# Two stages of a graph network: products moved off TensorE, a spread turned into a transfer, norm steps for four groups

## The chip, the cores and the metric

The kernel runs on one core of a Trainium2 chip, as one program. The metric is the time of one execution on the device in microseconds. The core has TensorE (matrix products, with its weight loads shown apart as PEld), VectorE (DVE), ScalarE (ACT), GpSimd (POOL), SyncE (SP, which here only issues transfers) and 16 DMA engines that are fed by queues of SP, ACT and POOL.

## The reference, cut to what matters

Two layers over a graph of 100,000 nodes with 128 features and 50,000 edges, which come sorted by their destination. All of it is float32.

```python
def layer0(x):                                  # GIN
    agg = segment_sum(x[src], dst, N)
    h = ((1 + eps) * x + agg) @ W1.T + b1
    h = relu(gamma * (h - mean(h, 0)) * rsqrt(var(h, 0) + BN_EPS) + beta)
    return h @ W2.T + b2
x = layernorm(x + layer0(x))

def layer1(x):                                  # 8 heads of 16
    q, k, v = heads(x @ Wq + bq), heads(x @ Wk + bk), heads(x @ Wv + bv)
    e = heads(edge_attr @ We)
    logits = sum(q[dst] * (k[src] + e), -1) / sqrt(16)
    ex = exp(logits - segment_max(logits, dst, N)[dst])
    alpha = ex / segment_sum(ex, dst, N)[dst]
    conv = segment_sum(alpha * (v[src] + e), dst, N) + x @ Wskip + bskip
    h = ln(conv + x, g1, b1)
    return ln(gelu(h @ Wf1 + bf1) @ Wf2 + bf2 + h, g2, b2n)
return layernorm(x + layer1(x))
```

## The kernel before

The program is a row of stages, and all engines wait for each other between them: `layer0_sums` (to 1099 us; gathers and sums per edge, and the statistics of the batch norm), `nodes0` (1103 to 1835 us), `edges1` (1847 to 3238 us), `joins1`, and `nodes1` (3290 us to the end). Nodes go in groups of 512 rows (196 groups, four blocks of 128 rows each), edges in batches of 512 (98 batches, four blocks of 128). Within a stage every engine walks over the same index with a body of its own (`walk`): the first 16 rounds and the last ones are written out, and those between run in a hardware loop of eight rounds. The body takes several indices at once: `back(j, u, lag)` gives the group or batch that is `lag` rounds behind. Semaphores join the engines. Nothing else orders the work: each engine does what stands in its body, in that order.

`nodes0`, for one group. SP loads the rows `xs` and `ags`. VectorE makes `h = (1 + eps) x + agg` (L946). TensorE turns `h` into `turned` (L1014), ScalarE copies it to `hT` (L961), TensorE multiplies by W1 (L1022), ScalarE applies the batch norm and relu to give `rT` (L970). TensorE then adds three things in PSUM, into a bank of `y_p`: the bias b2 (L1044, a product of ones with three bf16 parts), x by the identity matrix (L1032), and `rT` with W2 (L1035). VectorE takes the statistics of `y_p` (L922). For pairs of groups, VectorE works through nine small steps of 128x8 elements (L929 to L937, and L902 to L913), between which ScalarE takes a square root (L990). ScalarE normalises three blocks of the group (L982) and VectorE the fourth (L894), both from `y_p`; ScalarE's queue stores the group to `x1` (L997). POOL gathers rows of `x1` by dst for each batch (L1422), as soon as the groups that a batch needs are stored, and writes them to `xd_rows` (L857). SP's loads into a slot of `xs` wait for `y_ready` of the group eight earlier (L869).

`edges1`, for one batch. POOL gathers the source rows (L332), SP loads `xd`, the edge attributes, the rows of two groups for the skip product, and the breaks between segments. TensorE's round, in this order: the logits of the batch two back are turned (L1334); the skip products of two groups (L1343, each behind a bias product, L1044); for the batch one back, the bias of q (L1044), q (L1355), k (L1358, L1359); for the batch two back, four transposes of a broadcast column that spread dst over the free axis into `wide` (L1369), and the maxima (L1371); twelve transposes of the new batch's rows (L1381 to L1383); for the batch two back again, the sums within the block: four products of `same` with `exv` (L1388, 128 columns, into `wide`) and four with `ex` (L1389, 8 columns, into `misc`); the transposes of the groups' x (L1400), and v (L1411, L1412). A float32 product of 128 columns is two instructions in the trace.

VectorE's round: the segment maxima by two scans (L1278, L1281), `same` (L1285, dst of the row equal to dst of the column, from `wide`), `diff` (L1288), a copy of the maxima, `exv = v * ex` (L1295), then `qk` (L1302) and the logits (L1306) of the batch one back, then the reciprocal of the sums of the weights (L1312), a copy of them (L1315) and `att` (L1318), and the copies of the next indices (L337, L338). ScalarE's round: two copies of the skip products (L1225), the copy of q (L1234), `ex` (L1240), three copies that empty the transposes' banks (L1245 to L1247, `xT_ready`), two copies of the turned x (L1251). The transposes of x (L1400) write the banks that L1245 and L1246 empty, and wait for all three copies. POOL scatters `att` (L327) with a DMA that adds.

Of the kernel before, what the change touches and what calls it, by code (L numbers as in the profile page):

```python
# [27 lines left out]
ALU = mybir.AluOpType  # L28
ACT = mybir.ActivationFunctionType
F32 = mybir.dt.float32  # L30
# [69 lines left out]
def build(nc, x, src, dst, edge_attr, W1, gamma, beta, W2, b2, eps, Wq, bq, Wk, bk, Wv, bv, We, Wskip, bskip,  # L100
# [21 lines left out]
    xd_rows = nc.dram_tensor("xd_rows", [NB, P, T, D], F32).ap()  # L122
    soft_side = nc.dram_tensor("soft_side", [NI, 2 * H], F32).ap()
# [15 lines left out]
    with ExitStack() as ctx:  # L139
# [46 lines left out]
        bq_3 = keep("bq_3", [3, T, D], BF16)  # L186
# [23 lines left out]
        with ExitStack() as part:  # L210
# [18 lines left out]
            with nc.Block() as block:  # L229
# [67 lines left out]
                def _(pe):  # L297
# [15 lines left out]
                    g2_row, b2n_row, b2_3, bq_3, bskip_3)  # L313
# [5 lines left out]
               Wq_s, Wk_s, Wv_s, We_s, onesB, bq_3, NG, group, geometry, skipped, Wskip_s, bskip_3)  # L319
# [31 lines left out]
def layer0_sums(nc, sem, NB, NG, N, NI, CI, PI, group, geometry, x, agg, sums_out, side, ident, idx_cols,  # L351
# [3 lines left out]
                g2_row, b2n_row, b2_3, bq_3, bskip_3):  # L355
# [3 lines left out]
    with ExitStack() as part:  # L359
# [27 lines left out]
        bias = sb("bias", [1, 3, D])  # L387
        part_b = sb("part_b", [1, 3, 3, T, D], BF16)
        rest = sb("rest", [1, 3, D])
# [18 lines left out]
        s_keys, s_keyb, s_item = sem("keys_out"), sem("keys_in"), sem("item_steps")  # L408
        s_rowo, s_rowi, s_brko = sem("item_rows_out"), sem("item_rows_in"), sem("breaks_out")
# [16 lines left out]
        with nc.Block() as block:  # L426
# [33 lines left out]
            def _(sp):  # L460
                for i in range(NB):
                    for n in range(2 * NZ * i // NB, 2 * NZ * (i + 1) // NB):
                        zero_part(sp, n)
                    if i == 0:
                        sp.dma_start(keys.rearrange("a (b i) -> (a b) i", i=2 * T),
                                     ends[:].rearrange("b t e -> b (t e)")).then_inc(s_keys, 16)
                    if i == 2:
# [12 lines left out]
                    if 24 <= i < 27:  # L480
                        n = i - 24
                        sp.wait_ge(s_bp, 5)
                        for r in range(3):
                            sp.dma_start((b2_3, bq_3, bskip_3)[n][r:r + 1], part_b[0:1, n, r]).then_inc(s_wb, 16)
# [30 lines left out]
                sp.wait_ge(s_wb, 9 * 16)  # L515
# [6 lines left out]
            def _(act):  # L522
# [3 lines left out]
                def row(v):  # L526
# [6 lines left out]
                         (bias[:, 0, :], row(b2)), (bias[:, 1, :], row(bq)), (bias[:, 2, :], row(bskip)),  # L533
# [30 lines left out]
                act.wait_ge(s_w, 16 * 33)  # L564

            @block.vector
            def _(dve):
# [27 lines left out]
                def bias_parts(dve):  # L595
                    dve.wait_ge(s_w, 16 * 33)
                    dve.tensor_scalar(eps1[:], eps1[:], 1.0, None, ALU.add).then_inc(s_v, 1)
                    left = bias[:, 0:3, :]
# [77 lines left out]
            def _(pe):  # L676
                for i in range(NB + 1):
# [7 lines left out]
                    if i >= 1:  # L685
# [5 lines left out]
                        if b == 20:  # L691
                            pe.wait_ge(s_begins, 5)
                            pe.transpose(reach_T, reach[:], ident[0:NB, 0:NB])
                            pe.wait_ge(s_w, 16 * 33)
# [103 lines left out]
def nodes0(nc, sem, NG, NB, N, group, geometry, x, agg, x1, xd_rows, idx_cols, need_x1, eps1, ident, W1T, W2T,  # L798
           bn_scale, bn_shift, onesB, b2_3):
    assert NG % 2 == 0  # L800
    with ExitStack() as part:
# [18 lines left out]
        turned, lin1, y_p = ps("n0_turned", 2), ps("n0_lin1", 2), ps("n0_y", S)  # L820
# [6 lines left out]
        lin1_ready, rT_ready, y_ready = sem("n0_lin1_ready"), sem("n0_rT_ready"), sem("n0_y_ready")  # L827
# [977 lines left out]
```

## Time and profile before

| | |
|---|---|
| runs | 4849.01, 4846.69, 4842.74 us |
| median | 4846.69 us |
| profiled execution | 4851.09 us, its span 4849.3 us |
| mean granted TensorE clock | 0.899 |
| TensorE busy | 4112.8 us, 85% |
| VectorE busy | 2625.7 us, 54% |
| ScalarE busy | 2222.6 us, 46% |
| GpSimd busy | 3266.9 us, 67% |

The span is the time from the first to the last instruction of the profiled execution. Busy times are sums over stages of different kinds. The granted clock is TensorE's as a share of its full speed; its two levels are 2.4 GHz (1.00) and 1.2 GHz (0.50).

### The profile page before, as it was taken

The page shows a single profiled execution, that of the slowest core. Times are in us where ns is not written, and L with a number is a line of the kernel's source. Part 1 is how long each engine was busy: PE and PEld are TensorE (multiplying, and loading weights), DVE is VectorE, ACT ScalarE, POOL GpSimd, SP SyncE. Part 2 cuts the span into 40 slices and gives each one's busy share as a digit, 9 for nine tenths or more (in the row PEclk, how much of TensorE's full clock was granted, in tenths as well). Part 3 has the DMA queues.
Part 4 walks back from the last instruction along what each step waited for, and adds up shares of the span by engine and source line. Part 5 has one row for each costly group of instructions (what it writes and reads, how often), then busy time and mean ns, then how long its engine had stood idle before and what let it go on. Part 6 is the DMA issues. An engine that isn't in the chain of part 4 may idle for free. (4 is left out here: it accounts for less than half of the span.)

```text
span 4849.3 us, 80047 instructions
## 1 busy us (share of the span) xinstructions
PE 4112.8 (85%) x20730; PEld 2816.9 (58%) x20730; DVE 2625.7 (54%) x7878; ACT 2222.6 (46%) x4605; POOL 3266.9 (67%) x3295
## 2 busy tenths in 40 slices
PE   3545366668999996999999999967999999999997
PEld 2444255555555555888888888853444444444443
DVE  2211132226777761333333333336888898898997
ACT  0111000005666662333333333314888888888887
POOL 5777777773766765655555555536777777777777
PEclk8666577669999997999999999978999999999999
DMA  5988698877898984544444444423344343343442
GB/s 199 345 304 299 241 326 291 280 250 232 292 297 291 299 265 120 149 139 144 142 135 141 142 135 142 137 67 120 133 138 135 134 138 134 134 138 133 135 138 83
DMA packets 510493, 909.19 MB, mean 187 GB/s; under 512 B 134200, under 2 KB 147092, under 8 KB 510264
## 3 DMA queue, kind: packets, MB, share of 16 engines
q1 hardware_dynamic: 392670, 684.71, 42.4%
q0 software_dynamic: 71008, 143.16, 9.8%
q10 hardware_dynamic: 46586, 78.43, 4.7%
q8 instruction: 124, 2.03, 0.2%
q14 instruction: 105, 0.86, 0.1%
HBM read 555.84 MB, written 362.04 MB: 189 GB/s over the span
## 5 line engine op out<-in xcount | busy, mean ns | idle before, releaser
L332 POOL DMA_INDIRECT e_xs<-x,e_idx x392 | 416.7, 1063 | 444.3 <-issue 430.5
L779 POOL TENSOR_TENSOR n_norms_root<-n_norms_spread,half 128x12 f32<-128x12 f32 x205 | 467.9, 2282 | 355.4 <-DVE n_norms_spread L769 355.3
L1643 PE MATMUL n_lin_p<-n_hT,Wf_s 128*128 128x512 f32 x1568 | 704.9, 592 | 1.9 <-ACT n_hT L1665 1.9
L1623 PE MATMUL n_lin_p<-n_act_T,Wf_s 128*128 128x512 f32 x1568 | 703.3, 591 | 3.5 <-DVE n_wT L1699 3.5
L1679 ACT ACTIVATE n_act_T<-n_lin_p,bf_col 128x512 f32<-128x512 f32 (+1 forms) x784 | 537.8, 686 | 288.1 <-PE n_lin_p L1643 286.2
L1422 POOL DMA_INDIRECT n_xd<-x,idx_cols x392 | 425.7, 1086 | 253.5 <-POOLq L847 143.9
L332 POOL DMA_INDIRECT l_rows<-in_x,idx_cols x392 | 398.8, 1017 | 155.3 <-issue 152.9
L327 POOL DMA_INDIRECT agg<-e_att,e_idx x392 | 390.7, 997 | 151.7 <-issue 118.0
L720 PE MATMUL l_G<-l_h 128*128 128x129 f32 x1564 | 312.7, 371 | 204.1 <-DVE l_h L651 202.9
L327 POOL DMA_INDIRECT agg<-l_sums_back,idx_cols x392 | 400.6, 1022 | 119.5 <-issue 112.5
L1643 PEld LDWEIGHTS n_lin_p<-n_hT,Wf_s 128*128 128x128 f32 x1568 | 283.0, 191 | 283.8 <-issue 281.3
L1623 PEld LDWEIGHTS n_lin_p<-n_act_T,Wf_s 128*128 128x128 f32 x1568 | 282.3, 190 | 283.7 <-issue 279.5
L720 PEld LDWEIGHTS l_G<-l_h 128*128 128x128 f32 x1564 | 278.2, 271 | 238.8 <-DVE l_h L651 238.6
L699 PE MATMUL l_total<-l_rows,l_same 128*128 128x128 f32 x784 | 179.4, 402 | 266.6 <-issue 231.7
L961 ACT ACTIVATE n_hT<-n_turned 128x512 f32<-128x512 f32 x196 | 117.5, 599 | 605.3 <-PE n_turned L1014 551.0
L1285 DVE TENSOR_TENSOR e_same<-e_wide,e_dst_f 128x512 f32<-128x512 f32 x98 | 67.8, 692 | 577.4 <-PE e_wide L1369 577.4
L651 DVE SCALAR_TENSOR_TENSOR l_h<-l_x,eps,l_agg 128x512 f32<-128x512 f32 x196 | 147.3, 752 | 367.1 <-DMA l_agg<-agg 353.1
L699 PEld LDWEIGHTS l_total<-l_rows,l_same 128*128 128x128 f32 x784 | 155.9, 296 | 298.8 <-issue 264.9
L793 ACT ACTIVATE n_o<-n_res,n_norms_shift,n_norms_rstd 128x128 f32<-128x128 f32 (+1 forms) x782 | 323.9, 508 | 4.9 <-POOL n_norms_shift L785 4.9
L1772 POOL TENSOR_TENSOR n_wg<-n_wn,g_row 128x512 f32<-128x512 f32 x196 | 320.9, 1637 | 0.0
L616 DVE TENSOR_TENSOR l_same<-l_spread,dst_cols 128x512 f32<-128x512 f32 x98 | 67.8, 692 | 430.4 <-PE l_spread L682 424.6
L793 ACT ACTIVATE n_wn<-n_w_p,n_norms_shift,n_norms_rstd 128x128 f32<-128x128 f32 (+1 forms) x782 | 293.3, 461 | 6.3 <-POOL n_norms_shift L785 6.2
(244 smaller groups left out, 9409.9 us busy)
## 6 DMA issues: line engine op xcount, KB each, us to landing
n_agg<-agg SPq DMA_DIRECT2D x390, 256.0 KB, 3.5
agg<-zeros SPq DMA_DIRECT2D x50, 1000.0 KB, 5.4
x<-zeros SPq DMA_DIRECT2D x50, 1000.0 KB, 4.9
l_x<-in_x SPq DMA_DIRECT2D x195, 256.0 KB, 4.2
l_agg<-agg SPq DMA_DIRECT2D x195, 256.0 KB, 4.3
n_x<-in_x SPq DMA_DIRECT2D x195, 256.0 KB
x<-n_o ACTq DMA_DIRECT2D x195, 256.0 KB
e_x_rows<-x SPq DMA_DIRECT2D x195, 256.0 KB
```

What stands on the lines that cost most here:

```text
L327: return pool.indirect_dma_start(dram, bass.IndirectOffsetOnAxis(index, 0), rows, None, bounds_check=last_row, oob_is_err=False)
L332: return pool.indirect_dma_start(rows, None, dram, bass.IndirectOffsetOnAxis(index, 0), bounds_check=last_row)
L651: dve.scalar_tensor_tensor(out=h[0:p, s, 0:t, 0:D], in0=xs[0:p, u, 0:t], scalar=eps1[0:p], in1=ags[0:p, u, 0:t], op0=ALU.mult, op1=ALU.add ...
L699: mm = pe.matmul(cols(total[:, b % 2])[:, t, :], same[:, b % 2, t, :], rows[:, b % S, t, :], start=True, stop=True)
L720: mm = pe.matmul(G[:, 0:D + 1], h[0:p, u % S, c, 0:D], h[0:p, u % S, c, :], start=first, stop=last)
L779: pool.tensor_tensor(n.root[:, u], n.spread[:, u], by_kind(half), ALU.pow).then_inc(n.root_ready, 1)
L793: last = act.activation(to[0:p, c, :], y[0:p, c, :], ACT.Identity, bias=n.shift[0:p, ub, kind, c:c + 1], scale=n.rstd[0:p, ub, kind, c:c + 1])
L1422: return pool.indirect_dma_start(rows, None, dram, bass.IndirectOffsetOnAxis(index, 0), bounds_check=last_row, oob_is_err=False)
L1623: mm = pe.matmul(lin2_p[:, 0:t * p], Wf2_s[:, f, :], act_T[:, ub % 2, f, 0:t * p], start=(f == 0), stop=(f == F - 1))
L1643: pe.matmul(lin1_p[:, f, 0:t * p], Wf1_s[:, f * D:(f + 1) * D], hT[:, ub % S, 0:t * p], start=True, stop=True).then_inc(lin1_ready, 1)
L1679: act.activation(act_T[:, ub % 2, f, 0:t * p], lin1_p[:, f, 0:t * p], ACT.Gelu, bias=bf1_col[:, f:f + 1]).then_inc(gelu_ready, 1)
L1772: pool.tensor_tensor(wg[0:p, ub % 2, 0:t], wn[0:p, ub % 2, 0:t], g2_row[0:p, 0:t], ALU.mult).then_inc(wg_ready, 1)
```

## The change

Edge stage. The weights `ex` become the last eight columns of each block of `exv`, so the sums of the weights come out of the same product, which has 136 columns: three blocks in `wide`, the fourth in `misc`. The reciprocals, the copies of the sums and `att` are done in two pieces accordingly. `dst` is written to DRAM once, during `layer0_sums`, and for each batch SP issues a transfer that brings its 512 values to all 128 partitions (`dst_b`, four slots); `same` compares with it, and the four transposes go. The bias of q is added by VectorE from a row that lies on all partitions (`bq_row`, loaded once); TensorE's bias product and ScalarE's copy of q go. The transpose of the logits waits for `att_ready` in place of `den_kept`.

First node stage. TensorE's product of x with the identity goes: VectorE adds x to the product in PSUM and writes `y` to SBUF, from where the statistics and the normalising steps read it. The product needs two banks of PSUM instead of four. The nine norm steps and the square root are done for four groups at a time. The lags and the order of the rounds of VectorE, ScalarE and TensorE change: ScalarE does o (nine back), rT (2), hT (1), the store (10), sqrt (7); VectorE does y (4), the later norm steps (8), h, statistics (4), the last block of o (9), the earlier norm steps (7); TensorE does the first product (2), the transposes (1), the second product (3).

```diff
 # layer0_sums
+                    if i == 1:
+                        sp.dma_start(dst_rows, dst_f[:].rearrange("b t e -> b (t e)")).then_inc(s_dst, 16)
...
+                    loads.append((bq_row[:, t, :], row(bq).to_broadcast([P, D])))
...
 # nodes0, VectorE
+                        dve.wait_ge(lin2_ready, gb + 1)
+                        if late(jb):
+                            dve.wait_ge(o_ready, gb - U + 1)
+                        dve.tensor_tensor(y[0:p, ub, 0:t], rows(lin2[:, ub % 2], p, t), xs[0:p, ub, 0:t], ALU.add)\
+                           .then_inc(y_ready, 1)
+                    jd, ud, gd = back(j, u, 8)
+                    if ud % Q == 0 and works(gd, NG):
+                        v = slice(ud, ud + Q)
+                        k = jd * (U // Q) + ud // Q
+                        dve.wait_ge(deviation_ready, k + 1)
+                        dve.reciprocal(guess[:, v], deviation[:, v]).then_inc(guess_ready, 1)
...
+                            last = dve.bn_stats(stat[0:p, ub, c, :], y[0:p, ub, c, :])
...
 # nodes0, TensorE
+                        pe.wait_ge(rT_ready, g + 1)
                         if not isinstance(g, int) or g >= 2:
+                            pe.wait_ge(y_ready, g - 1)
+                        add_bias(pe, lin2[0:p, ub % 2, 0:t * D], onesB, b2_3, p, t)
-                        pe.matmul(y_p[0:p, ub % S, 0:t * D], ident[0:p, 0:p],
-                                  xs[0:p, ub, 0:t].rearrange("p t d -> p (t d)"), start=False, stop=False)
...
 # edges1, SP
+                        if late(r):
+                            sp.wait_ge(same_ready, ib - S + 1)
+                        sp.dma_start(dst_b[:, s].rearrange("p t e -> p (t e)"),
+                                     dst_rows[bass.ds(ib, 1)].to_broadcast([P, T * P])).then_inc(dst_b_in[s], 16)
...
 # edges1, ScalarE
-                        act.activation(q[:], q_p[:], ACT.Copy).then_inc(q_ready, 1)
...
 # edges1, VectorE
+                        dve.wait_ge(dst_b_in[s], (r + 1) * 16)
                         dve.wait_ge(dstf_ready, ib + 1)
-                        dve.tensor_tensor(same[:], wide[:], dst_f[:, ub].unsqueeze(2).to_broadcast([P, T, P]),
+                        if not isinstance(ib, int) or ib >= 1:
+                            dve.wait_ge(sums_ready, ib)
+                        dve.tensor_tensor(same[:], dst_b[:, s], dst_f[:, ub].unsqueeze(2).to_broadcast([P, T, P]),
                                           ALU.is_equal).then_inc(same_ready, 1)
...
+                        dve.wait_ge(kq_ready, ib + 1)
+                        dve.tensor_tensor(q[:], q_p[:], bq_row[:].rearrange("p t d -> p (t d)"), ALU.add)\
+                           .then_inc(q_ready, 1)
...
 # edges1, TensorE
-                            pe.wait_ge(den_kept, ib)
+                            pe.wait_ge(att_ready, ib)
                         pe.transpose(logitT_p, logit[:], ident[:]).then_inc(logitT_ready, 1)
...
-                        add_bias(pe, q_p[:], onesB, bq_3, P, T)
...
-                            mm = pe.transpose(wide[:, t, :], dst_f[:, ub, t:t + 1].to_broadcast([P, P]), ident[:])
-                        mm.then_inc(spread_ready, 1)
...
                         pe.wait_ge(exv_ready, ib + 1)
+                        pe.wait_ge(top_kept, ib + 1)
                         for t in range(T):
-                            pe.matmul(wide[:, t, :], same[:, t, :], exv[:, t, :], start=True, stop=True)
-                            mm = pe.matmul(den_p[:, t * H:(t + 1) * H], same[:, t, :], ex[:, t * H:(t + 1) * H],
-                                           start=True, stop=True)
+                            mm = pe.matmul(sum_of(t), same[:, t, :], exv[:, t, :], start=True, stop=True)
                         mm.then_inc(sums_ready, 1)
```

## Rows read from the trace of the kernel before

**Rows 1.** The page, part 1: busy time, share of the span and instructions of each engine.
```profile
PE 4112.8 (85%) x20730; PEld 2816.9 (58%) x20730; DVE 2625.7 (54%) x7878; ACT 2222.6 (46%) x4605; POOL 3266.9 (67%) x3295
```

**Rows 2.** Stretches: busy us (count) by engine, then granted clock, DMA share, GB/s.
```profile
700.00:796.00 96.00, 57.11 (x282) 50.97 (x281) 26.43 (x35) 0.00 (x0) 73.73 (x74) 0.70 0.86 282
...
1400.00:1500.00 100.00, 100.00 (x480) 58.99 (x479) 72.27 (x294) 67.50 (x156) 65.90 (x66) 1.00 0.90 292
...
2106.28:2132.44 26.16, 25.70 (x205) 22.52 (x203) 9.83 (x26) 9.12 (x18) 16.55 (x17) 1.00 0.51 149
...
2132.44:2158.60 26.16, 22.14 (x147) 18.49 (x146) 5.87 (x15) 5.64 (x11) 16.10 (x16) 0.87 0.49 151
```

**Rows 3.** Timeline of POOL in the edge stage: start, length, line, idle time before.
```profile
1961.87 1.07 POOL L332 DMA_INDIRECT e_xs<-x,e_idx  x1 [2.67 <-issue]
...
1971.31 0.98 POOL L327 DMA_INDIRECT agg<-e_att,e_idx  x1 [0.30 <-issue]
...
1974.95 1.07 POOL L332 DMA_INDIRECT e_xs<-x,e_idx  x1 [2.66 <-issue]
```

**Rows 4.** Timeline of one edge batch, TensorE's matmuls and weight loads (PEld).
```profile
3134.15 0.39 PE L1044 MATMUL e_q_p<-bq,onesB 3*128 3x512 bf16 x1
...
3134.46 0.97 PEld L1355 LDWEIGHTS e_q_p<-Wq_s,e_xdT 128*128 128x128 f32 x8 [0.23 <-issue]
...
3137.25 0.60 PE L1369 MATMUL e_wide<-ident,e_dst_f 128*128 128x128 f32 x4
...
3137.78 0.24 PE L1371 MATMUL e_misc<-ident,e_top 32*128 32x32 f32 x1
...
3137.95 0.33 PE L1381 MATMUL e_xsT_p<-ident,e_xs 128*128 128x128 f32 x1
...
3139.71 0.30 PEld L1388 LDWEIGHTS e_wide<-e_exv,e_same 128*128 128x128 f32 x2 [0.47 <-DVE e_exv L1295]
...
3141.41 0.50 PEld L1400 LDWEIGHTS e_xsT_p<-ident,e_x_rows 128*128 128x128 f32 x4
```

**Rows 5.** Timeline of the same batch, VectorE and ScalarE.
```profile
3137.89 0.69 DVE L1285 TENSOR_TENSOR e_same<-e_wide,e_dst_f 128x512 f32<-128x512 f32 x1 [5.59 <-PE e_wide L1369]
...
3138.49 0.18 DVE L1288 TENSOR_TENSOR e_diff<-e_logit,e_misc 128x32 f32<-128x32 f32 x1
...
3138.97 0.69 DVE L1295 TENSOR_TENSOR e_exv<-e_v_p,e_ex 128x512 f32<-128x512 f32 x1 [0.19 <-ACT e_ex L1240]
...
3139.52 0.60 ACT L1245 ACTIVATE e_xsT<-e_xsT_p 128x512 f32<-128x512 f32 x1 [0.59 <-PE e_eaT_p L1383]
...
3139.57 0.68 DVE L1302 TENSOR_TENSOR e_qk<-e_k_p,e_q 128x512 f32<-128x512 f32 x1
```

**Rows 6.** Timeline of the first edge batches, where no sums lie between.
```profile
1878.93 0.60 ACT L1245 ACTIVATE e_xsT<-e_xsT_p 128x512 f32<-128x512 f32 x1 [0.71 <-PE e_eaT_p L1383]
...
1880.55 0.42 PEld L1400 LDWEIGHTS e_xsT_p<-ident,e_x_rows 128*128 128x128 f32 x4 [1.89 <-ACT e_eaT L1247]
```

**Rows 7.** Groups by line, 1140 to 1800 us: count, busy, mean ns, idle before.
```profile
L982 ACT ACTIVATE n_o<-n_y,n_shift,n_rstd 128x128 f32<-128x128 f32 x558 | 217.6, 474 | 4.5 <-DVE n_shift L913 0.7
...
L990 ACT ACTIVATE n_deviation<-n_spread 128x8 f32<-128x8 f32 x92 | 19.2, 209 | 154.3 <-DVE n_spread L937 154.3
...
L902 DVE RECIPROCAL n_guess<-n_deviation 128x8 f32<-128x8 f32 x93 | 17.8, 191 | 0.0
...
L937 DVE SCALAR_TENSOR_TENSOR n_spread<-n_both,n_gap 128x8 f32<-128x8 f32 x92 | 15.6, 170 | 3.1
```

**Rows 8.** Timeline of one group of nodes0, TensorE.
```profile
1787.23 1.13 PE L1032 MATMUL n_y<-n_x,ident 128*128 128x512 f32 x2
...
1788.20 1.05 PE L1035 MATMUL n_y<-W2T,n_rT 128*128 128x128 f32 x8
```

**Rows 9.** Timeline of TensorE in layer0_sums.
```profile
969.12 1.16 PE L720 MATMUL l_G<-l_h 128*128 128x129 f32 x8 [0.45 <-DVE l_h L651]
...
972.48 2.09 PE L720 MATMUL l_G<-l_h 128*128 128x129 f32 x8 [2.20 <-DVE l_h L651]
```

More of the change, by code:

```diff
@@ L386, in layer0_sums @@
         W2_l = sb("W2_l", [D, D])
-        bias = sb("bias", [1, 3, D])
-        part_b = sb("part_b", [1, 3, 3, T, D], BF16)
-        rest = sb("rest", [1, 3, D])
+        bias = sb("bias", [1, 2, D])
+        part_b = sb("part_b", [1, 2, 3, T, D], BF16)
+        rest = sb("rest", [1, 2, D])
         edge_f = sb("edge_f", [NB, NG])
@@ L799, in nodes0 @@
            bn_scale, bn_shift, onesB, b2_3):
-    assert NG % 2 == 0
+    Q = 4
+    assert NG % Q == 0 and U % Q == 0
     with ExitStack() as part:
@@ L953, in body @@
                 def body(j, u):
-                    jb, ub, g = back(j, u, 2)
+                    jb, ub, g = back(j, u, 9)
+                    if works(g, NG):
+                        p, t = geometry(g)
+                        r, s = turn_of(jb, ub)
+                        act.wait_ge(shift_ready, jb * (U // Q) + ub // Q + 1)
+                        if late(r):
+                            act.wait_ge(x1_out[s], r * 16)
+                            act.sem_inc(groups_in_x1, 1)
+                        for c in range(t - 1):
+                            last = act.activation(o[0:p, s, c, :], y[0:p, ub, c, :], ACT.Identity,
+                                                  bias=shift[0:p, ub, c:c + 1], scale=rstd[0:p, ub, c:c + 1])
+                        last.then_inc(o_ready, 1)
+                    jb, ub, g = back(j, u, 2)
+                    if works(g, NG):
+                        p, t = geometry(g)
+                        r, s = turn_of(jb, ub)
+                        act.wait_ge(lin1_ready, g + 1)
+                        if late(r):
+                            act.wait_ge(lin2_ready, g - S + 1)
+                        act.activation(rT[:, s, 0:t * p], lin1[:, ub % 2, 0:t * p], ACT.Relu,
+                                       bias=bn_shift[:], scale=bn_scale[:]).then_inc(rT_ready, 1)
+                    jb, ub, g = back(j, u, 1)
                     if works(g, NG):
@@ L997, in body @@
                         act.dma_start(group(x1, g), o[0:p, ub % S, 0:t]).then_inc(x1_out[ub % S], 16)
-                walk(act, NG, 9, body)
+                    jb, ub, g = back(j, u, 7)
+                    if ub % Q == 0 and works(g, NG):
+                        v = slice(ub, ub + Q)
+                        act.wait_ge(spread_ready, jb * (U // Q) + ub // Q + 1)
+                        act.activation(deviation[:, v], spread[:, v], ACT.Sqrt, scale=1.0 / D)\
+                           .then_inc(deviation_ready, 1)
+                walk(act, NG, 10, body)
                 for g in range(NG - S, NG):
@@ L1006, in body @@
                 def body(j, u):
+                    jb, ub, g = back(j, u, 2)
+                    if works(g, NG):
+                        p, t = geometry(g)
+                        pe.wait_ge(hT_ready, g + 1)
+                        if not isinstance(g, int) or g >= 2:
+                            pe.wait_ge(rT_ready, g - 1)
+                        pe.matmul(lin1[:, ub % 2, 0:t * p], W1T[:], hT[:, ub % S, 0:t * p],
+                                  start=True, stop=True).then_inc(lin1_ready, 1)
                     jb, ub, g = back(j, u, 1)
@@ L1100, in edges1 @@
         begun = sem("e1_begun")
+        dst_b_in = [sem(f"e1_dst_b_in{s}") for s in range(S)]
         xd_in = [sem(f"e1_xd_in{s}") for s in range(S)]
```

241 lines of the change are left out of this document (98 added, 143 removed).

## The prediction, made before the result was known

> **What bounds the kernel now.** I read the page's first two parts for the engines' shares, then busy time and granted clock in stretches of single stages, then the timeline of one round of each changed loop, then idle times by line. TensorE is the busiest engine, 85% [rows 1], but the stages differ [rows 2]. In the first node stage (nodes0, 1103 to 1835 us) TensorE is busy 100 of 100 us at the full granted clock, with the DMA engines at 0.90, VectorE at 72.3 and ScalarE at 67.5. In the edge stage (edges1, 1847 to 3238 us) it is busy 25.70 of 26.16 us, clock 1.00, DMA at 0.51, VectorE at 38%. So both are paced by TensorE, and TensorE work removed from them is worth time until another engine is late. The first stage (layer0_sums) is not: TensorE is busy 57 of 96 us there at a mean clock of 0.70, and gains nothing from less TensorE work. The last stage (nodes1) and the joins are not touched.
>
> The sum is made against the profiled execution: 4851.09 us, of which 4849.3 is span and 1.8 lies around it. It is 4.4 us above the median of 4846.69, and inside 0.2% (about 10 us), which is about what a measurement of this kernel can tell from no change.
>
> **Edge stage, 98 batches, one each 13.08 us** [rows 3]. I follow TensorE through one batch [rows 4].
>
> The q bias goes from TensorE: its matmul starts at 3134.15 and the first weight load of q follows at 3134.46, behind 0.23 us in which the loads stand still. The bias has such a gap of its own ahead of it, which I put at 0.2. Without it q starts at about 3134.15 - 0.2 = 3133.95: 0.51 us saved. The addition on VectorE is one 128x512 operation with a PSUM operand, like qk (0.68 us, pitch 0.72) [rows 5]; ScalarE's copy of q (0.60 us) goes. VectorE waits for k (about 3137.4) and does this work while TensorE transposes, so it costs nothing unless VectorE becomes late (below).
>
> The four transposes that spread dst go from 3137.25 on at a pitch of 0.11 us (eight loads of q take 0.97, so 0.11 each): 0.44 us from TensorE. In their place comes a DMA of 256 KB a batch, 25 MB in all, on SP's queue. A batch now moves 149 GB/s x 13.08 us = 1.95 MB at a DMA share of 0.51 [rows 2]; 0.26 MB more in a shorter batch makes a share of 0.62. It is issued four batches ahead, so it is hidden. VectorE's comparison (same) no longer waits for TensorE and slides into its idle time ahead of the top maxima's transpose; the chain diff, exp, exv is some 0.4 us shorter, as same lay inside it (3137.89 to 3138.49) [rows 5].
>
> The sums of the weights ride in the sums product: 16 instructions (3139.71 to 3141.41, 1.70 us) [rows 4] become 8 of 136 columns, estimated at 0.11 x 136/128 = 0.118 us each, 0.94 us. That would be 0.76 us, and another 0.4 from the earlier exv. But I don't count most of it. Behind the sums TensorE transposes x, into the banks that ScalarE empties with three copies behind the twelve transposes. In the first batches, where no sums lie between, this wait shows: copies start at 1878.93, TensorE's load at 1880.55, after 1.89 us of waiting for the third copy [rows 6]. So from the first copy to that load it takes 1.62 us. In the steady batch the twelve transposes start at 3137.95 and the first copy at 3139.52, 1.57 us later [rows 4, 5]; so the transposes of x can't start before 1.57 + 1.62 = 3.19 us behind the twelve. Now they start 3141.41 - 3137.95 = 3.46 us behind. Only 0.27 us of this edit reaches the path; some 0.9 us a batch becomes a TensorE wait on ScalarE.
>
> Per batch 0.51 + 0.44 + 0.27 = 1.22 us, so 11.86; over some 97 batches 118 us. Bounds: nothing of the third term, 0.95 x 97 = 92 us; all of it (0.51 + 0.44 + 0.76 + 0.4 = 2.1), 204 us, if the copies were not binding.
>
> Is another engine late at 11.86? VectorE was busy 9.83 us in two batches [rows 2] and gets 0.72 more in one, so 5.6 of 11.86. In order, from the transpose of the maxima (3137.78 now): exv done 1.5 us on, q 2.05, qk 2.8, logit 3.5, then reciprocal, copies and att (each now in two pieces, some 0.2 us more) at 4.95. The next logit transpose, which now waits for att and not for the copies, comes behind the wait on ScalarE (0.17 + 3.19), eight transposes (0.9) and v's 16 products (1.8), at 6.06. That leaves 1.1 us; were att late, the logit transpose, and behind it the skip products of the whole next batch, would stand still. POOL needs four gathers and four scatters, 1961.87 to 1972.29, 10.4 us, and idles 2.66 before the next [rows 3]: its floor is 10.7 to 11.4 us, below 11.86 but near. The stretches where the loop turns back (every eighth batch) hold TensorE at 22.14 of 26.16 us with the clock at 0.87 [rows 2]; I leave them as they are.
>
> **nodes0, 196 groups, one each 3.56 us** (660 us hold 558/3 = 186 groups [rows 7]). Adding x on TensorE takes from 1787.23 to 1788.20, 0.97 us a group [rows 8]. Without it TensorE needs 2.59 us. Then VectorE: busy 72.27 us in 28.1 groups, 2.57 each. It gains the addition, 0.69 (row of qk again), reading PSUM. It loses half of its norm steps: nine operations of 0.17 to 0.19 us for two groups, 0.77 a group, become the same nine for four, 0.40 with a little for the longer rows. So 2.57 + 0.69 - 0.37 = 2.89 us busy, and the nine are a chain at a pitch of 0.2 with a trip to ScalarE's sqrt in it (ScalarE waits 154.3 us for it now, 1.7 each time [rows 7]). The trip is covered by the new addition, which VectorE does between. I put VectorE's round at 3.2 to 3.3. The statistics and o read y from SBUF, not PSUM; bounds nothing either way for VectorE, and for ScalarE (2.40 busy a group) up to 0.15 more, hidden. The DMA engines' share of 0.90 in 3.56 us [rows 2] puts them at 3.20 if they could be always busy. With two resources at 3.2 and waits between, I take 3.35: 0.21 x 196 = 41 us. Bounds: 3.20 gives 70; nothing is gained at 3.56.
> The Trainium skill, "DMA: Bandwidth & Descriptors" (Specifications), gives a core about 358 GB/s of HBM; this stage moves 292 GB/s at its share of 0.90 [rows 2], which would be 324 at a share of 1. By the page the floor would be an estimated 2.9 us a group and DMA no bound; VectorE would still hold it near 3.3. I go by the row.
>
> SP's loads of xs wait for y, whose sum now stands four rounds behind the group and not five, so they start no later. POOL is busy 65.90 of 100 us [rows 2] and keeps step.
>
> **layer0.** Four more small loads, three less; a DMA of 0.2 MB behind the first gathers: within 2 us either way, taken as nothing.
>
> **Sum.** 4851.1 - 118 - 41 = 4692 us.
>
> **Rivals.**
> A. The copies don't bind, because ScalarE, freed from the q copy, starts them earlier or they end sooner than in the first batches. Then the edge stage pays 165 to 204 us (POOL holds it at 11.0 to 11.4): 4851 - 185 - 41 = 4625. For: nothing but ScalarE's idle time. Against: rows 6. Chance 0.13.
> B. nodes0 gives nothing: VectorE in its new order, with its steps behind ScalarE's sqrt, or the DMA engines, take 3.5 to 3.7 a group: 0 to +27 us, so 4733 to 4760. For: two resources near 3.2, many handovers. Chance 0.17.
> C. The edge stage gains only a little because the att wait ahead of the logit transpose, or POOL, ends last: at 12.6 a batch 47 us, sum 4763. For: POOL's gathers wait for an index copy behind att on VectorE. Chance 0.07.
> D. Slower: TensorE in nodes0, full until now, gets a pause of some 0.8 us in each group, and the granted clock falls from 2.4 to 1.2 GHz. In layer0_sums, where it waits 0.45 to 2.2 us between products, eight matmuls take 1.16 us in some places and 2.09 in others, and the mean is 0.70 [rows 2, 9]. At 2.09/1.16 = 1.8 times, TensorE would need 2.59 x 1.8 = 4.7 us a group: 196 x (4.7 - 3.56) = 223 us more, sum 4956. It decides from 3.56 + 118/196 = 4.16 us a group, some 60% of the groups at the low clock. For: rows 9. Against: at the low clock TensorE would have no pause left, and without pauses it stands at 1.00 in this stage now [rows 2]; and behind the pause of 1.89 us in the first edge batches the next four loads took 0.42 us, the full pace [rows 6]. The Trainium skill, "TensorE: Matmul & The Clock Gate" (A second HAM failure mode: psum-queue depth-cycling), says that small idle times between groups of matmuls can make the clock swing, which by itself speaks against this change. No row of an even round with one short pause shows it. Chance 0.09.
>
> **How the numbers follow.** My forecast (edge about 11.9, nodes0 about 3.35) has 0.54: 4655 to 4730. The range takes A, B and most of C: 4615 to 4775, leaving out some 0.16. Faster is everything but D and a remnant of B and C: 0.88. Within 0.2% is that remnant (0.03) and a part of D (0.01): 0.04. Slower is the rest of D: 0.08.
>
> **What would show it.** Edge: gathers 11.9 us apart; no q bias, no spread transposes; TensorE waits about 0.9 us ahead of the x transposes for ScalarE's third copy; same not waiting for TensorE; att done ahead of the logit transpose. nodes0: 3.3 to 3.4 us a group, TensorE at 75 to 80% with the clock at 1.00, VectorE at 85% or more, DMA share at 0.95. Wrong: a granted clock under 0.9 in nodes0, TensorE waiting for att, an edge batch under 11.4 us, or nodes0 at 3.56 or more.

## The result, and the profile after

The changed kernel takes 4558.53 us (median of 4, 4556.98 to 4560.88) against 4844.72 us before in the same comparison: a ratio of 0.9409, 95% interval 0.9392 to 0.9425. Forecast were 4692 us and a range of 4615 to 4775: the time fell, as forecast, and much further.

The profiled spans are 4849.3 and 4556.6 us, 292.7 apart. Cut at the first instruction of each stage: `nodes0` (first turn of h to the first gather of the edge stage) went from 740.1 to 644.4 us, 95.7 less; the edge stage with the joins (that gather to the first transpose of `nodes1`) from 1456.2 to 1255.5, 200.7 less; `layer0_sums` and `nodes1` together took 3.7 longer. The forecast had 41 and 118.

The stretches of the changed kernel that answer to [rows 2] (busy us and count by engine in the order PE, PEld, DVE, ACT, POOL; then clock, DMA share, GB/s):

```profile
1350.00:1450.00 100.00, 95.51 (x521) 62.25 (x519) 94.03 (x320) 85.13 (x181) 79.58 (x85) 1.00 1.01 357
...
2300.00:2323.00 23.00, 21.60 (x172) 19.14 (x172) 11.18 (x34) 7.92 (x16) 15.53 (x17) 1.00 0.63 188
...
2132.44:2158.60 26.16, 24.69 (x196) 21.96 (x196) 12.16 (x37) 7.92 (x16) 18.24 (x18) 1.00 0.58 174
```

In `nodes0` VectorE and TensorE are now both nearly full, and the clock stays at 1.00. In the edge stage TensorE has short pauses in each batch. The window that held a loop return before (clock 0.87, TensorE 22.14 of 26.16 us) shows nothing of the kind now, and from 1800 to 2900 us, all returns included, the granted clock is 1.00.

One steady edge batch, as in [rows 3 to 5], and what TensorE waited for between 1800 and 2910 us (total, times, longest):

```profile
2308.29 1.07 POOL L333 DMA_INDIRECT e_xs<-x,e_idx  x1 [1.61 <-issue]
...
2320.12 1.07 POOL L333 DMA_INDIRECT e_xs<-x,e_idx  x1 [1.58 <-issue]
```

```profile
2310.09 0.65 DVE L1300 TENSOR_TENSOR e_same<-e_dst_b,e_dst_f 128x512 f32<-128x512 f32 x1
...
2311.70 0.97 PEld L1376 LDWEIGHTS e_q_p<-Wq_s,e_xdT 128*128 128x128 f32 x8
...
2314.58 0.24 PE L1386 MATMUL e_misc<-ident,e_top 32*128 32x32 f32 x1
...
2314.76 0.33 PE L1396 MATMUL e_xsT_p<-ident,e_xs 128*128 128x128 f32 x1
...
2316.17 0.76 PEld L1404 LDWEIGHTS e_wide<-e_exv,e_same 128*128 128x128 f32 x6
...
2318.11 0.65 PE L1414 MATMUL e_xsT_p<-ident,e_x_rows 128*128 128x128 f32 x4 [0.75 <-ACT e_eaT L1260]
...
2318.68 0.55 DVE L1339 TENSOR_TENSOR e_att<-e_wide,e_rden 128x384 f32<-128x384 f32 x1
...
2320.83 0.27 PE L1356 MATMUL e_misc<-ident,e_logit 128*32 128x128 f32 x1
```

```profile
PE e_xsT_p L1414 <- ACT e_eaT L1260: 64.6, 94, 0.8
```

The batch takes 11.83 us (11.86 forecast; 11.82 on the mean over a loop). `same` stands in VectorE's idle time, q follows the skip products at once, and TensorE stands in front of the transposes of x until ScalarE's third copy is done.

The loop returns leave a trace in two more views: the queue that fetches instructions (packets, MB, share) and TensorE's idle time ahead of the first instruction of a batch. Before the change:

```profile
q8 instruction: 124, 2.03, 0.2%
```

```profile
PEld e_misc L1334 <- issue: 31.4, 9, 4.0
```

and after it:

```profile
q8 instruction: 40, 0.66, 0.1%
```

Nine times before the change, at each return of TensorE's edge loop, TensorE stood still some 3.5 us and waited for nothing the profile shows. Behind each of these pauses the granted clock stood at 0.50 for some us, about 85 us in all, and the batch that held the return took 19.6 to 21.2 us in place of 13.08 (from one `same` to the next). The 84 packets that went are 9.3 for each return. After the change no such pause is left, and no batch takes over 11.9 us.

The times of these packets in the two traces tie them to the pauses. In the changed kernel not one packet starts between 2014 and 2880 us, while the loop returns nine times. Before the change nine start in every pass of the loop, to its end. At the first return two start at 2145.17 and 2145.18 us and end by 2147.0, and TensorE stands still from 2145.60 to 2149.58.

### The profile page after: what moved, and what is told of

It is laid out like the page before. It is cut to its first block and busy times, and to the rows that moved or that the text cites. A ratio compares the mean times of both kernels' runs of the same rounds, so it can differ in the third digit from the quotient of the medians.

```text
span 4556.6 us, 77223 instructions
## 1 busy us (share of the span) xinstructions
PE 3751.7 (82%) x19064; PEld 2596.4 (57%) x19064; DVE 2718.7 (60%) x8025; ACT 2175.8 (48%) x4458; POOL 3244.6 (71%) x3295
## 5 line engine op out<-in xcount | busy, mean ns | idle before, releaser
L333 POOL DMA_INDIRECT e_xs<-x,e_idx x392 | 405.7, 1035 | 265.8 <-issue 251.9
L1436 POOL DMA_INDIRECT n_xd<-x,idx_cols x392 | 411.5, 1050 | 172.5 <-issue 115.1
L1752 DVE TENSOR_TENSOR n_z<-n_zs,n_norms_shift 128x512 f32<-128x512 f32 x196 | 296.2, 1511 | 0.5
```

What stands on the lines that cost most here:

```text
L333: return pool.indirect_dma_start(rows, None, dram, bass.IndirectOffsetOnAxis(index, 0), bounds_check=last_row)
L1436: return pool.indirect_dma_start(rows, None, dram, bass.IndirectOffsetOnAxis(index, 0), bounds_check=last_row, oob_is_err=False)
L1752: dve.tensor_tensor(z[0:pa, s, 0:ta], zs[0:pa, ua % 2, 0:ta], norms.shift[0:pa, ua, 0, 0:ta].unsqueeze(2).to_broadcast([pa, ta, D]), ALU.a ...
```

## The experiments

Where no range is given, a time is that of one execution. The kernel before took between 4830.9 and 4856.0 us over all comparisons, so small differences are read from batches and stages in the traces, not from these times.

**What became of the three edge terms.** Two kernels, each an edit of the changed one. In the first the sums of the weights are products of their own again:

```diff
-                            mm = pe.matmul(sum_of(t), same[:, t, :], exv[:, t, :], start=True, stop=True)
+                            pe.matmul(sum_of(t)[:, 0:D], same[:, t, :], exv[:, t, 0:D], start=True, stop=True)
+                            mm = pe.matmul(sum_of(t)[:, D:W], same[:, t, :], exv[:, t, D:W], start=True, stop=True)
```

> The changed kernel with the sums of the weights as four products of 8 columns beside four of 128, as before the change, in place of four of 136. All else stays, the two banks too. My step in the prediction: on the path of the steady batch this edit is worth at most 0.27 us. Then batches take 11.8 to 12.1 us and TensorE's wait on ScalarE falls from 0.69 to near 0. Rival: it is worth its TensorE time of 0.76 us, so 12.5 us or more, 65 us in all. By the theory 'length of the loop' it may bring the pauses back (16 instructions a batch more), which is seen apart from the steady batches.

Measured: 4564.89 us, the batch 11.82 us on the mean of a loop, and no wait on ScalarE to be seen, as TensorE is busy in all of a steady stretch:

```profile
2300.00:2400.00 100.00, 100.00 (x814) 91.17 (x813) 46.75 (x140) 33.01 (x67) 75.37 (x68) 1.00 0.62 182
```

Merging the sums is worth nothing on the path here, less even than the 0.27 us that I gave it: with and without it the transposes of x start 3.23 us behind the twelve (mean of fifty batches).

In the second, TensorE waits for each copy by itself:

```diff
-                        act.activation(xsT[:, u % 2], xsT_p[:], ACT.Copy)
-                        act.activation(xdT[:, u % 2], xdT_p[:], ACT.Copy)
+                        act.activation(xsT[:, u % 2], xsT_p[:], ACT.Copy).then_inc(xT_ready, 1)
+                        act.activation(xdT[:, u % 2], xdT_p[:], ACT.Copy).then_inc(xT_ready, 1)
...
-                        pe.wait_ge(xT_ready, i + 1)
...
                             p, t = geometry(g)
+                            pe.wait_ge(xT_ready, i * 3 + n + 1)
                             for c in range(t):
```

> The changed kernel, but each of ScalarE's three copies behind the twelve transposes counts by itself, and TensorE's transposes of x wait for the copy that empties their own bank, not for the third. My step in the prediction: TensorE's wait on ScalarE (0.69 us a batch) is what keeps the shorter sums off the path. Then the batch falls from 11.83 to 11.0 to 11.2 us, the wait on ScalarE to nearly nothing, and the time by 60 to 80 us, to 4480 to 4500. Rival: POOL or VectorE's att ends last as soon as TensorE is quicker; then the batch stays at 11.5 to 11.8 and a wait for att or for the gathers takes the place. It also parts two reasons for the lost pauses at the loop's return: if the instructions come in time only because TensorE waits in each batch, the pauses of some 4 us return here (nine batches of 17 to 20 us); if the length of the loop decides, they stay away, as no instruction but two waits is added.

Measured: 4476.44 us (4474.47 to 4477.71), ratio to the kernel before 0.9229 (0.9214 to 0.9244). The batch takes 10.9 us and the time is 4476, both a little under what I expected, and TensorE is full again:

```profile
2300.00:2400.00 100.00, 100.00 (x811) 90.89 (x810) 51.50 (x153) 36.76 (x74) 74.59 (x74) 1.00 0.67 198
```

No pause came back at the loop returns, though TensorE has no wait in which its instructions could catch up.

The same split, with the sums of the weights apart:

> The kernel with the split wait, with the sums of the weights as products of their own (four of 8 columns beside four of 128). Behind the one wait for ScalarE's three copies this cost nothing in the steady batch (11.77 to 11.87 us against the same). Here TensorE has no such wait. If the wait was what hid it, it costs its TensorE time now: 10.9 + 0.7 to 0.8 = 11.6 to 11.7 us a batch, some 70 us, 4545 to 4555 in all. Rival: nothing again, 4476, if the copies or POOL pace the batch at 10.9.

Measured: 4546.52 us, 11.71 us a batch. So the very edit that cost nothing behind the wait costs 0.8 us a batch without it, 70 us in all. The transposes of x start 0.2 us sooner here than with the sums apart behind the one wait: there the third copy still ended last, though the profile showed no idle time.

**What took the pauses at the loop's return away.** First the length of the loop. The pads are products that nothing reads, set where TensorE waits:

```diff
                         mm.then_inc(sums_ready, 1)
+                        for _ in range(13):
+                            pe.transpose(v_p[0:TH, 0:TH], ident[0:TH, 0:TH], ident[0:TH, 0:TH])
```

> The changed kernel, with 13 small transposes of 32x32 per batch added on TensorE between the sums and the transposes of x, where it waits for ScalarE (64.6 us over 94 batches, 0.69 each). They write a free bank and nothing reads them. TensorE's stretch of a batch thereby has as many products and weight loads as before the change (26 instructions more), but not their work. Theory 'length of the loop': in the kernel before, at nine loop returns, the comparison of dst came 19.6 to 21.2 us after the last one in place of 13.08, with 3.97 us in which TensorE waited for nothing the profile shows, and half clock behind; the instruction queue moved 124 packets against 40 after. The pauses went because TensorE's loop body got shorter. Then they come back here: nine batches of 18 to 20 us against 11.8, some 60 to 75 us, and over 100 packets of instructions; total about 4620 to 4650 us with up to 0.3 us a batch that the pads take beyond the wait. Rival 'other engines': the pauses went with the waits or with VectorE's and ScalarE's altered rounds; then all batches stay within 11.7 to 12.2 us and the time is 4560 to 4590.

> As the kernel with 13 added transposes, but with 5 a batch (10 instructions with their loads, 80 in a loop of eight batches). It says where between the two lengths the pauses begin. Theory 'length of the loop': either no pause at all (time as the changed kernel, 4555 to 4570) or the full pauses (4620 to 4640), and the instruction packets near 40 or over 100, not between. Rival 'other engines': no pause, whatever the count.

Measured: 4559.56 and 4560.38 us, 42 and 41 packets, no batch over 11.9 us. As an account of the old loop, length alone falls: a loop of the old length runs without pauses. Next, the loop of the kernel before was left as it is and only moved, once by taking over the new `nodes0`, which lies ahead of it in TensorE's stream and has fewer instructions, and once by 64 transposes ahead of it (`range(64)`, the line as above, before `walk(pe, ...)`):

> The kernel before with the first node stage of the changed one; the edge stage is that of before. If the two stages' gains are independent, nodes0 is about 96 us shorter (from the first turn of h to the first gather of the edge stage: 740 us before, 644 after) and the edge stage has 13.08 us a batch. Of the loop returns: the kernel with 13 added transposes had TensorE's loop as long as before and no pause, so the length alone is not the reason. New theory 'place': what decides is where TensorE's loop lies in its stream of instructions, which is fetched in packets of 2.03 MB / 124 = 16.4 KB; nodes0's TensorE code lies ahead of the loop and is shorter here, so the same loop lies elsewhere and the pauses may go: then 4690 us, with about 40 packets. Rival 'content': the pauses belong to this loop's own instructions or waits and stay: then 4755 us, over 100 packets.

> The kernel before with 64 small transposes (128 instructions with their loads) on TensorE ahead of its edge loop, in the time where it waits for the first gathers; nothing reads them. The loop itself is unchanged and lies 128 instructions further on. Theory 'place': the pauses at the loop's return change, most clearly by going: nine batches of 13.1 in place of 19.6 to 21.2 us, time 4780, some 40 packets of instructions. They may also stay, if this shift is not one that matters. Rival 'content': the pauses stay as they are, 4849 us.

Measured: 4687.14 and 4782.03 us. In both the nine pauses are gone, with 42 and 43 packets, and the largest batch in the loop is 13.17 us. The other queue of instructions (q14) moves 105 packets in all three, so the packets that go are those of the stream that was shifted. For the kernel before with 64 transposes ahead:

```profile
q8 instruction: 43, 0.70, 0.1%
```

```profile
2132.44:2158.60 26.16, 25.62 (x204) 22.54 (x202) 9.96 (x26) 9.12 (x18) 16.44 (x17) 1.00 0.51 150
```

One edit that does no work is worth 68 us. Then place and length together:

> The changed kernel with 24 small transposes a batch (48 instructions with their loads, 384 in the loop of eight batches; the kernel with 13 had 208 and no pause). The loop is thereby longer than before the change by a tenth. Theory 'length': it has a bound above that of the kernel before with 13 transposes, and pauses of some 4 us come here at each return, with over 100 packets. Theory 'content' (what the change took out or put in by kind): no pause, however long. The steady batch gets longer by some 0.9 us, as 24 transposes at some 0.07 us are more than the wait of 0.69 us; about 4630 to 4660 us without pauses, 70 more with.

> The changed kernel with 13 small transposes a batch in TensorE's edge loop (as long as the loop before the change, and without pauses), and 64 more ahead of the loop, so that it lies 128 instructions further on. Theory 'place and length': a loop of this length has places with and without pauses. Where it lay it had none; here it may have them (nine returns with 3 to 6 us more in the two batches behind, some 125 packets of instructions, about 4595 us) or not (4560). Theory 'content' (only the loop of before pauses): none, at 41 or 42 packets.

> The changed kernel with 24 small transposes a batch in the loop (pauses at all nine returns, 125 packets), and 64 more ahead of the loop. Theory 'place and length': if only the place decides, this shift takes the pauses away as it did for the kernel before (4562 us, 41 to 43 packets); if a loop this long is too long wherever it lies, they stay (4595 to 4605 us, 120 packets or more).

> The kernel before with 16 small transposes (32 instructions) ahead of TensorE's edge loop in place of 64. With 64 the pauses were gone. Theory 'place': a small shift may leave the loop where it still pauses (4849 us, some 124 packets) or not (4780 us, some 43). Nothing between is expected: the pauses are there at all nine returns or at none.

Measured, with the packets and the pauses at the nine returns:

| TensorE's edge loop | moved by | time, us | packets | pauses, mean |
|---|---|---|---|---|
| before | 0 | 4850.52 | 124 | nine, 3.5 us |
| before | 32 instructions | 4840.03 | 124 | nine, 2.1 us |
| before | 128 instructions | 4782.03 | 43 | none |
| before, behind the new nodes0 | | 4687.14 | 42 | none |
| changed | 0 | 4558.53 | 40 | none |
| changed + 13 a batch (as many products and loads as before) | 0 | 4559.56 | 42 | none |
| changed + 13 a batch | 128 | 4596.44 | 124 | nine, 2.9 us |
| changed + 24 a batch | 0 | 4598.70 | 125 | nine, 2.8 us |
| changed + 24 a batch | 128 | 4593.48 | 126 | nine, 1.9 us |

The moved loop with 13 pads has the view of before (idle time ahead of the first instruction of a batch, total, times, longest):

```profile
PEld e_misc L1356 <- issue: 26.0, 9, 3.3
```

A loop of the old length pauses at one place and not at another; the longer one paused at both places tried. The pauses and the packets always come together: in a pass of the loop nine packets are fetched, or none. But I had expected nothing between full pauses and none, and the place also sets how long a pause is: 32 instructions leave the packets and shorten the pauses by 1.4 us each. The 24 pads missed my expectation too: they cost the steady batch nothing (11.85 us, where I expected 0.9 more), and their pauses cost some 45 us of the edge stage and not 70.

What a pause costs is its own length and the half clock behind it. For the kernel before that is 31.4 us of pauses and half of the 85 us at half clock, 74 us; the two kernels without pauses, by `nodes_only` and by 64 transposes, have edge stages 69.7 and 74.5 us shorter. What the bound is, in instructions or packets, the runs don't say; nor whether the shorter loop of the changed kernel could pause elsewhere.

**What paces nodes0.** First the norm steps for pairs again (`Q = 2`), x still on VectorE:

> The changed kernel with the norm steps of the first node stage for two groups at a time, as before the change; x stays on VectorE. VectorE's nine steps and the trip to the square root then come twice as often. In the changed kernel VectorE is busy 93.8% of 2.91 us a group. If VectorE paces the stage, the steps for pairs cost some 0.4 to 0.5 us a group: 3.3 to 3.4 us, the stage 80 to 95 us longer, 4640 to 4655 us (this is about the period I had predicted for the change). Rival: TensorE paces it (2.70 us in the rounds without norm steps) and VectorE has room: then 2.9 to 3.05 us a group, at most 25 us more.

Measured: 4581.34 us, 3.17 us a group, between the two expectations. VectorE is as full as with four groups, TensorE less:

```profile
1350.00:1450.00 100.00, 89.61 (x476) 57.49 (x476) 94.81 (x367) 78.46 (x175) 74.74 (x79) 1.00 0.97 329
```

So VectorE follows its work: 3.17 x 0.948 = 3.00 us a group busy here, 2.91 x 0.938 = 2.73 in the changed kernel (its share from 1150 to 1650 us). The norm steps for four are worth 0.26 us a group.

Then the traffic, with the rows of agg loaded for eight groups only:

```diff
-                        sp.dma_start(ags[0:p, u, 0:t], group(agg, g)).then_inc(rows_in[u], 16)
+                        if not late(j):
+                            sp.dma_start(ags[0:p, u, 0:t], group(agg, g)).then_inc(rows_in[u], 16)
...
-                        dve.wait_ge(rows_in[u], (j + 1) * 32)
+                        dve.wait_ge(rows_in[u], j * 16 + 32)
```

> The changed kernel, but the first node stage loads the rows of agg only for the first eight groups and uses those again for all others: a quarter of the stage's traffic is left out, and its numbers are other ones. In the changed kernel the DMA engines stand at a share of 1.00 to 1.01 there, with 356 GB/s, and my prediction took a bound of 3.20 us a group from a share of 0.90 at 3.56. With half of the gathers left out the groups still came at 2.91 us, with a share of 0.98. If DMA paces the groups in any way, they come here at 2.6 to 2.75 us with a share of 0.8. If the rounds of VectorE and TensorE do, 2.90 to 2.92, and the stage ends within 5 us of the changed kernel's.

Measured: 4555.41 us, 2.91 us a group:

```profile
1350.00:1450.00 100.00, 95.10 (x516) 61.68 (x514) 94.37 (x321) 85.06 (x182) 79.89 (x84) 1.00 0.87 269
```

DMA doesn't pace the groups: with a quarter of the traffic gone they keep their step. Nor does it set the stage's end, as the stage takes 642.9 us (644.4 with agg).

Then POOL, with `range(T // 2)` in the gathers of `nodes0` (and in the wait for them), so that half of the rows by dst are left out:

> The changed kernel with two of the four gathers of each batch in the first node stage: half of the rows by dst are left out (zeros stand there), so the edge stage computes with other numbers at the same pace. In the changed kernel POOL's gathers come 5.87 us a batch one behind the other until 1742 us, while TensorE ends near 1683. My reading: POOL is what ends this stage now; with half the gathers (some 3.3 us a batch) it follows the groups at 5.8 us for two, and the stage ends some 10 to 15 us behind TensorE, about 45 us earlier: 4510 to 4520 us. Rival: the DMA engines, whose share is 1.00 to 1.01 in the stage, pace the groups; they have an eighth of the traffic less here (two of 16 parts), so the groups themselves come faster, at 2.6 to 2.7 in place of 2.91 us. Both may hold: the groups' pace says which.

Measured: 4522.69 us, the groups at 2.91 us as ever, the stage 606.6 us in place of 644.4: 38 us less, where I expected 45. The groups are through earlier, but POOL is behind them: in the changed kernel TensorE's last turn of h begins at 1680.7 us, and POOL goes on gathering and writing to 1742.5:

```profile
1739.58 1.00 POOL L1436 DMA_INDIRECT n_xd<-x,idx_cols  x1 [0.30 <-issue]
...
1741.97 0.54 POOL L866 DMA_DIRECT2D xd_rows<-n_xd  x1 [0.23 <-DMA n_xd<-x,idx_cols]
```

Last, the split wait together with the write of the gathered rows issued by SP, 13 batches' rounds later (the core of the edit):

```diff
-                        pool.dma_start(xd_rows[c], xd[:, c % U]).then_inc(xd_out[c % U], 16)
...
+                    if u % 2 == 1:
+                        k = (u - XD_LAG) // 2
+                        c, r, s = j * (U // 2) + k, j + k // S, k % S
+                        if works(c, NB):
+                            sp.wait_ge(xd_in[s], (r + 1) * T * 16)
+                            to = xd_rows[c] if isinstance(c, int) else xd_rows[bass.ds(c, 1)].rearrange("b p t d -> (b p) t d")
+                            sp.dma_start(to, xd[:, s]).then_inc(xd_out[s], 16)
```

> The kernel with TensorE's split wait for the three copies (10.9 us a batch in the edge stage), and in the first node stage the write of the gathered rows moved from POOL's queue to SP's, 13 batches' rounds behind, with four slots for the rows in place of eight. With half the gathers the stage ended 33 us earlier at the same pace of the groups, so POOL ends it. The writes take 0.59 us of 5.87 a batch, with their waits 0.9: POOL then needs some 5.2 us, less than the 5.82 of two groups. I expect the stage 25 to 35 us shorter: 4443 to 4452 us. Rival: SP's loads stand behind the writes and the groups come later, or the DMA engines at a share of 1 give the gathers no more: no gain, 4470 to 4480 us.

Measured: 4451.29 us (4446.02 to 4452.19), ratio to the kernel before 0.9187 (0.9164 to 0.9210), the best of all. `nodes0` takes 624.8 us, 19.6 less than in the changed kernel, less than I expected; POOL's last gather starts at 1725.4 in place of 1739.6. This version rests on these inputs. Their destinations are spread evenly, so all groups that a batch needs are loaded before SP waits for that batch's gathers; if a needed load stood behind that wait in SP's order, neither could go on.

## Why the prediction was wrong, point by point

The forecast is 133 us too high. Two steps make nearly all of it: the loop returns, which it put at nothing (69.7 us), and the round of `nodes0`, which it put at 3.35 us (the stage gave 95.7 us in place of 41).

**Edge stage, steady batch: right in sum, one term credited to the wrong edit.** Forecast 13.08 to 11.86, measured 11.82. The q bias gave its 0.51 us (from the first load of the second skip block to q's first load 1.40 us before, 0.89 after), the spread its 0.44 (from q to the transpose of the maxima 3.32 and 2.88 us). The transposes of x start 3.35 us behind the twelve in the batch shown, and 3.23 on the mean of fifty batches; the forecast had 3.19, and before it was 3.47 on the mean. So 0.24 of the 0.27 us came, and another 0.09 from the first of these transposes to v (0.91 and 0.82 us). But it wasn't the merged sums that gave the 0.24, as the kernel with the sums apart has the same 3.23. In both kernels the sums start 1.34 us behind the twelve in place of 1.77, because `same` no longer stands between the maxima and `diff` and `exv` is ready sooner: the gain belongs to the spread. TensorE's new wait on ScalarE is 0.69 us a batch where I had 0.9. `att` ends 4.65 us behind the transpose of the maxima (forecast 4.95), the logit transpose begins 1.6 us later, POOL idles 1.6 us: rivals A and C did not come, and the split wait shows that A's 200 us were there to be had, by another edit. The DMA share that the forecast scaled to 0.62 is 0.64 by its own numbers, and 0.63 measured. 97 batches x 1.26 us make 122 us.

**The loop returns: the step that failed outright.** I wrote "I leave them as they are", and asked neither what the pause in that stretch hung on nor whether an edit would move it. The pauses went, and that is 69.7 us, by the edge stage of the kernel with only the new `nodes0` (1386.5 against 1456.2 us). This gain belongs neither to q's bias nor to the spread nor to the sums as such; the same (74.5 us) was had by moving the old loop 128 instructions. That it came with this change is luck. With the steady batches' 122 it leaves 9 us of the stage's 200.7 unassigned, at its two ends.

**nodes0: the mechanism right, the size wrong.** VectorE did become the engine that sets the round, by its own work (2.89 us busy forecast, 2.73 measured). The step "I put VectorE's round at 3.2 to 3.3" added some 0.35 us of handovers to that. Measured are 0.18 us of VectorE's idle time a group, of which 0.07 is a wait for TensorE, and a round of 2.91. TensorE was not at 75 to 80% but at 95: its 2.59 us a group came out at 2.78 busy, so it is close behind VectorE. In the trace each of VectorE's large operations starts before the one ahead of it has ended (y at 1407.00, h at 1407.61, the statistics at 1408.27, where the first two last 0.69 and 0.74 us), and the trip to ScalarE's square root is hidden by the addition, as forecast. By the lines, VectorE's durations grew from 2.80 to 3.07 us a group, 0.27 and not the 0.32 of the forecast (the last block of o takes 347 ns where it reads SBUF, and took 404 where it read PSUM), and their overlap grew from 0.23 to 0.34. The groups of the changed kernel, 1150 to 1650 us (count, busy, mean ns, idle before):

```profile
L930 DVE BATCH_NORM_STATS2 n_stat<-n_y 128x6 f32<-128x128 f32 x687 | 148.5, 278 | 0.0
...
L897 DVE TENSOR_TENSOR n_y<-n_lin,n_x 128x512 f32<-128x512 f32 x172 | 118.6, 690 | 21.7 <-PE n_lin L1038 12.4 <-issue 8.3
...
L939 DVE TENSOR_SCALAR n_o<-n_y,n_rstd,n_shift 128x128 f32<-128x128 f32 x172 | 59.7, 347 | 0.0
...
L904 DVE RECIPROCAL n_guess<-n_deviation 128x16 f32<-128x16 f32 x43 | 10.4, 243 | 0.0
```

The addition cost the 0.69 us that qk's row gave. The second floor, 3.20 us from the share of the DMA engines, was no floor: the share is not in proportion to the bytes (0.90 at 292 GB/s, 0.87 at 269, 1.01 at 357), and a stage with less traffic kept its pace. The Trainium skill's 358 GB/s ("DMA: Bandwidth & Descriptors", Specifications) is near what the stage moved, 357, and 361 in the last version; it still was not what held the groups, as the kernel without agg shows. At 2.91 us the groups alone would give 0.65 x 196 = 127 us; POOL, which I passed with "keeps step", falls behind and gives the stage 95.7.

**Rivals B and D.** No mean round of 3.5 us or more, and no low clock: with a round of 2.91 us TensorE is busy 95% and stays at 1.00. The swing of the clock from small idle times that the Trainium skill describes ("TensorE: Matmul & The Clock Gate", A second HAM failure mode: psum-queue depth-cycling) did not come in `nodes0`. Inside `nodes0` and the edge loop, the ends of the stages apart, half clock showed only behind the pauses of the loop returns (3.1 to 4.0 us in the kernel before, down to 1.8 in that moved by 32 instructions).

**layer0.** 3.4 us more in this profile, and from 0.8 less to 8.7 more in those of other kernels, some of them with this stage unchanged (7.1 more in one): an effect of the change can't be told from that.

## What to carry to other kernels

Before costing an edit, look at what a pause of unknown cause hangs on: time in which an engine "waits for nothing" at each return of a loop, with packets on the instruction queue, can come or go with an edit ahead of the loop, and idle instructions ahead of it show whether it does (here 128 did, 32 didn't). Cost an engine's round by its busy time first and add handovers only where the trace shows them as idle time; a DMA share below 1 was no speed limit that could be scaled here. Work removed behind a wait is worth nothing until the wait goes too: split a wait on the last of several copies into waits for the one that is needed.

## What the runs showed of the hardware that was not expected

TensorE's loop of eight edge batches was fetched again in each pass at some places and not at others, at equal length: 124 packets of 16.4 KB (2.03 MB / 124) against 42 or 43, and 37 us (padded kernel) to 68 us (kernel before) of time for 128 instructions of offset. The cost is a pause at each return, 1.9 to 3.5 us on the mean of a kernel, and the half clock behind it. DMA shares up to 1.01 at 357 GB/s stood beside groups that were paced by something else.
